# Routing weights spread over the partitions by DMA in place of a selection matmul, in an eight-core mixture-of-experts and attention kernel

### What does this kernel compute?

```python
x = x + 0.5 * ffn(layernorm(x))       # x: 16 sequences of 512 tokens of 128 features, float32
x = x + attention(layernorm(x))       # 16 heads of 64, causal, rotary
x = x + 0.5 * ffn(layernorm(x))       # the same weights as before

def ffn(x):
    scores = sigmoid(x @ gate_w.T)                      # 32 experts
    choice = scores + gate_bias
    masked = choice where its group of 8 experts is among the best 2 of 4 groups, else 0
    topk_idx = top_k(masked, 8)
    topk_w = scores[topk_idx]; topk_w = topk_w / (topk_w.sum() + 1e-20) * 2.5
    outs[e] = (silu(x @ expert_gate[e].T) * (x @ expert_up[e].T)) @ expert_down[e].T    # inner size 64
    shared = (silu(x @ shared_gate.T) * (x @ shared_up.T)) @ shared_down.T              # inner size 128
    return sum of topk_w[e] * outs[e] over the 8 chosen experts + shared
```

### What does the change do?

The weights stay float32. They are transposed to 32 x 512, copied to one SBUF tile, stored to a DRAM scratch once in a turn, and read back for each pair by two DMAs that broadcast one row of 512 to 64 partitions each, into a ring of four SBUF tiles. VectorE weighs with that tile. The selection matrix, its matmuls and the split into three parts are gone. All these transfers are issued by SyncE, in the order shown; the load of weights `n` waits until weighing `n - 4` is done (`hidden_up`). Routing of the second sequence in turn 0 is done up to two steps earlier, the transposes of the weights too, and weighing in turns 2 and 3 begins a step later. The diff, cut to its core:

```diff
@@ -70,7 +70,8 @@
 LAG = 2
 DOWN_LAG = 3
-FIRST_WEIGHTED = {0: 9, 2: 5, 3: 4}
+FIRST_WEIGHTED = {0: 9, 1: 3, 2: 6, 3: 5}
+WEIGHT_TILES = 4
 RING = 8
 PARTS = 4
...
@@ -81,7 +82,8 @@
 POOL_CHUNK = 3
 CHUNK_STEPS = (0, 1, 2, 3, 12, 13, 14, 15)
-W_T_AT = ((0, FIRST_WEIGHTED[0] - 1), (1, LAG), (2, FIRST_WEIGHTED[2] - 1), (3, FIRST_WEIGHTED[3] - 1))
+W_T_AT = ((0, 6), (1, 0), (2, 3), (3, 2))
+WEIGHTS_FIRST = 8
 START_AT = (28, 30, 32, 34, 36)
 VALUES_AT = (30, 32, 35, 37)
...
@@ -136,10 +138,6 @@
     c["center"] = (np.eye(P) - 1.0 / P).astype(np.float32)
     c["ident16"] = bf16_bits(np.eye(P))
-    sel = np.zeros((SPLIT * E, PAIRS, 2, I), np.float32)
-    for r in range(SPLIT * E):
-        sel[r, (r % E) // 2, (r % E) % 2, :] = 1.0
-    c["sel_expert"] = bf16_bits(sel.reshape(SPLIT * E, PAIRS * P))
     sel = np.zeros((NH, HP, 2, D), np.float32)
     for r in range(NH):
         if r % HEAD_ROWS < HEADS:
...
@@ -276,7 +273,8 @@
             return m if m < HP else m - 3 if m > HP + 3 else 0
         NE, NG = SUB * E, SUB * GROUPS
-        w_t = [sb(f"w_t{i}", [SPLIT * E, T], BF16) for i in range(2)]
+        w_t = sb("w_t", [E, T])
+        weights = [sb(f"weights{i}", [P, T]) for i in range(WEIGHT_TILES)]
         zero_fix, logit, inv_logit, silu_logit, score, choice = (
             sb(n, [P, NE]) for n in ("zero_fix", "logit", "inv_logit", "silu_logit", "score", "choice"))
         hi4, lo4 = sb("hi4", [P, NG, 4]), sb("lo4", [P, NG, 4])
...
@@ -412,6 +411,19 @@
                     a, b = CHUNKS[c]
                     sp.dma_start(stage[:, a * STEP_COLS:b * STEP_COLS],
                                  dram["w_ffn"][:, a * STEP_COLS:b * STEP_COLS]).then_inc(staged[c], 16)
+
+                def spread_weights(n):
+
+                    r, p = divmod(n, PAIRS)
+                    if p == 0:
+                        sp.wait_ge(w_t_up, r + 1)
+                        sp.dma_start(w_t_dram[r * E:(r + 1) * E, :], w_t[:]).then_inc(w_t_stored, 16)
+                        sp.wait_ge(w_t_stored, 16 * (r + 1))
+                    need(sp, hidden_up, n - WEIGHT_TILES + 1)
+                    for e in range(2):
+                        at = r * E + 2 * p + e
+                        sp.dma_start(weights[n % WEIGHT_TILES][e * I:(e + 1) * I, :],
+                                     w_t_dram[at:at + 1, :].broadcast_to([I, T])).then_inc(weights_in[n % WEIGHT_TILES], 16)
                 sp.dma_start(x_tile(0), dram["x"][:, 0:T]).then_inc(x_loaded[0], 16)
                 for name in FIRST:
...
@@ -431,6 +443,8 @@
                 sp.dma_start(rot[0][:], dram["rot_q"]).then_inc(rot_in, 16)
                 sp.dma_start(rot[1][:], dram["rot_k"]).then_inc(rot_in, 16)
+                for n in range(WEIGHTS_FIRST):
+                    spread_weights(n)
                 sp.wait_ge(chunk_hi, len(CHUNKS))
                 sp.wait_ge(chunk_lo, len(CHUNKS))
                 for i in range(len(W_PIECES)):
...
@@ -438,12 +452,19 @@
                 for a, b in BACK:
                     sp.dma_start(w_saved_dram[:, a * W_STEP:b * W_STEP],
                                  w[:, a * W_STEP:b * W_STEP].bitcast(F32)).then_inc(w_saved, 16)
+                for n in range(WEIGHTS_FIRST, SEQS * PAIRS):
+                    spread_weights(n)
                 sp.wait_ge(w_saved, 16 * len(BACK))
                 pieces = [(s * T, (s + 1) * T) for s in range(SEQS - 1)]
                 pieces += [((SEQS - 1) * T + i * T // 2, (SEQS - 1) * T + (i + 1) * T // 2) for i in range(2)]
+                for n in range(SEQS * PAIRS, (TURNS - 1) * PAIRS + WEIGHTS_FIRST):
+                    spread_weights(n)
                 for i, (a, b) in enumerate(pieces):
+                    if i == 1:
+                        for n in range((TURNS - 1) * PAIRS + WEIGHTS_FIRST, TURNS * PAIRS):
+                            spread_weights(n)
                     sp.wait_ge(tile_done, SEQS + i + 1)
                     sp.dma_start(out_dram[:, a:b], x[:, a:b]).then_inc(stored, 16)
                 sp.wait_ge(stored, 16 * len(pieces))
...
@@ -505,12 +526,12 @@
                     last.then_inc(logits_ps, 1)
                 def w_t_mm(r):
-                    pe.wait_ge(split_up, r + 1)
+                    pe.wait_ge(norm_up, r + 1)
                     if r == 2:
                         pe.wait_ge(one_up, SEQS * HP)
                     for j in range(SUB):
-                        last = nc.tensor.transpose(w_t_ps(r)[:, j * P:(j + 1) * P], w_split[:, j, :], ident16[:])
+                        last = nc.tensor.transpose(w_t_ps(r)[:, j * P:(j + 1) * P], w_norm[:, j * E:(j + 1) * E], ident[:])
                     last.then_inc(w_t_in_ps, 1)
...
@@ -540,18 +561,6 @@
                     xs = [part[:] for part in xn_parts[g % 2]]
                     mm3(up_ps[k % 2][:], [w_ffn(p, 1, i) for i in range(2)], xs).then_inc(up_up, 1)
-                def wbc_mm(k):
-                    g, p = divmod(k, STEPS)
-                    if p == 1:
-
-                        pe.wait_ge(w_t_up, g + 1)
-                        if g == SEQS:
-                            pe.wait_ge(o_up, ALL_HEADS)
-
-                    need(pe, hidden_up, routed(k) - 1)
-                    nc.tensor.matmul(wbc_ps[:], sel_expert[:, (p - 1) * P:p * P], w_t[g % 2][:],
-                                     start=True, stop=True).then_inc(wbc_up, 1)
-
                 def down_mm(k):
                     g, q = divmod(k, STEPS)
                     pe.wait_ge(hi_up, k + 1)
...
@@ -574,13 +583,10 @@
                 def ffn_step(k, own, layer):
                     g, p = divmod(k, STEPS) if own else (None, None)
-                    weighted = [j for j in at_step(hidden_step, k, layer) if j % STEPS > 0]
                     if own and k not in GATES_AHEAD:
                         gate_mm(k)
                     if (g, p) == (1, 9):
                         rstd_mm(2)
-                    for j in weighted[:-1]:
-                        wbc_mm(j)
                     if 0 in layer and k in START_AT:
                         first_projection(START_AT.index(k))
                     if g == 2:
...
@@ -593,21 +599,16 @@
                         w_t_mm(g)
                     downs = at_step(down_step, k, layer)
-                    downs_first = len(downs) if len(weighted) > 1 else 0
-                    for j in downs[:downs_first]:
-                        down_mm(j)
-                    for j in weighted[-1:]:
-                        wbc_mm(j)
-                    for j in downs[downs_first:]:
+                    for j in downs:
                         down_mm(j)
                     if g == 0:
                         if p == 2:
                             center_mm(1)
                         if p == 4:
                             var_mm(1)
+                        if p == 7:
+                            rstd_mm(1)
                         if p == 9:
-                            rstd_mm(1)
-                        if p == 11:
                             logits_mm(1)
                     if g == 1:
                         if p == LAG + DOWN_LAG:
...
@@ -878,8 +879,8 @@
                 def take_w_t(r):
                     act.wait_ge(w_t_in_ps, r + 1)
-                    need(act, wbc_up, (r - 1) * PAIRS)
-                    copy(w_t[r % 2][:], w_t_ps(r)[:, 0:T]).then_inc(w_t_up, 1)
+                    need(act, w_t_stored, 16 * r)
+                    copy(w_t[:], w_t_ps(r)).then_inc(w_t_up, 1)
                 def chunk_high(c):
                     act.wait_ge(staged[c], 16)
...
@@ -918,9 +919,9 @@
                             chunk_high(5)
                         if p == 3:
                             center_out(1)
+                        if p == 10:
+                            act_of_logits(1)
                         if p == 12:
-                            act_of_logits(1)
-                        if p == 14:
                             xn_high(1)
                     if g == 1:
                         if p == 3:
...
@@ -1116,7 +1117,7 @@
                 def ffn_step(k, own, layer):
                     g, p = divmod(k, STEPS) if own else (None, None)
-                    if (g, p) == (0, STEPS - 1):
+                    if (g, p) == (0, 14):
                         mask_groups(1)
                     if (g, p) == (3, 0):
                         mask_groups(3)
...
@@ -1131,9 +1132,9 @@
                         if p == 5:
                             rstd_step(1)
                             diag_step(1)
-                        if p == 13:
+                        if p == 11:
                             scores_of(1)
-                        if p == 14:
+                        if p == 12:
                             xn_low(1)
                     if g == 1:
                         if p == 7:
...
@@ -1255,7 +1256,7 @@
             @block.vector
             def _(dve):
-                LINKS = 20
+                LINKS = 18
                 tt = nc.vector.tensor_tensor
```

(47 more changed lines are left out.)

### What did one profiled run look like?

The page is one execution under the profiler, slowest core; times in us unless marked ns, Lnnn a source line. Parts: engine busy times, 40 slices in busy tenths (PEclk is TensorE's granted clock), DMA queues, the critical chain, the costliest instruction groups (busy, mean ns, idle before and its releaser), DMA issues.

```text
span 460.4 us, 6533 instructions; the slowest of 8 cores (453.7 to 460.4 us)
## 1 busy us (share of the span) xinstructions
PE 425.6 (92%) x2078; PEld 306.7 (67%) x2078; DVE 328.9 (71%) x705; ACT 290.9 (63%) x659; POOL 275.0 (60%) x227
## 2 busy tenths in 40 slices
PE   6868969999889999999999999999998699987997
PEld 3545647767556777777777777776866457765774
DVE  1596788758877677677787777777358984697555
ACT  3533542655547788798878888888668545443543
POOL 1362683567763657768676678876721757562652
PEclk9998997999999999999999999999789999998999
DMA  7909920000000000000000000104130021000000
GB/s 173 312 20 323 370 72 1 2 0 1 0 1 1 1 0 1 0 2 0 2 0 3 0 1 13 57 2 171 48 159 1 1 99 39 0 1 1 23 3 23
DMA packets 4866, 22.21 MB, mean 48 GB/s; under 512 B 1056, under 2 KB 1824, under 8 KB 4064
## 3 DMA queue, kind: packets, MB, share of 16 engines
q1 hardware_dynamic: 4256, 15.11, 10.0%
q0 software_dynamic: 576, 6.68, 4.0%
HBM read 14.58 MB, written 7.21 MB: 47 GB/s over the span
## 4 chain that ended last, share of the span: by engine, by line
PE 61%; DVE 9%; issue 4%; POOL 3%; ACT 2%; DVEq 0%; POOLq 0%; ACTq 0%
PE gate_or_scores L455 9%; PE up_or_transposed L668 7%; PE gate_or_scores L456 5%; PE gate_or_scores L457 5%; PE weights_or_heads L680 4%; PE weights_or_heads L682 4%; PE gate_or_scores L658 3%; PE out_ps L455 2%; PE out_ps L456 2%; PE out_ps L457 2%; PE qk_ps L455 2%; PE weights_or_heads L552 2%; PE qk_ps L457 1%; PE qk_ps L456 1%; PE up_or_transposed L457 1%
## 5 line engine op out<-in xcount | busy, mean ns | idle before, releaser
L1492 DVE TENSOR_REDUCE neg_max<-gate_or_scores 128x1 f32<-128x384 f32 (+1 forms) x127 | 58.7, 484 | 53.2 <-PE gate_or_scores L658 53.1
L967 ACT ACTIVATE stage<-gate_or_scores,neg_max 128x384 f32<-128x384 f32 (+1 forms) x127 | 66.5, 527 | 8.7 <-DVE neg_max L1492 5.7
L975 ACT CAST e_cols_hi<-up_or_transposed 128x512 fp32r<-128x512 f32 (+1 forms) x96 | 49.2, 515 | 32.3 <-PE up_or_transposed L668 28.8
L1089 POOL TENSOR_TENSOR hidden_lo<-hidden,hidden_hi 128x512 fp32r<-128x512 f32 x35 | 45.3, 1294 | 35.5 <-ACT hidden_hi L906 34.7
L901 ACT ACTIVATE hidden<-gate_or_scores 128x512 f32<-128x512 f32 x47 | 28.0, 596 | 46.9 <-PE gate_or_scores L457 46.9
L1500 DVE TENSOR_TENSOR e_cols_lo<-up_or_transposed,e_cols_hi 128x512 fp32r<-128x512 f32 (+1 forms) x96 | 54.0, 590 | 4.2 <-ACT e_cols_hi L975 4.2
L668 PE MATMUL up_or_transposed<-ident,stage 128*128 128x128 f32 x320 | 52.2, 279 | 0.5 <-ACT stage L967 0.5
L455 PE MATMUL gate_or_scores<-k_hi,q_hi 64*128 64x384 f32 (+1 forms) x127 | 49.5, 390 | 0.3 <-ACT stage L967 0.3
L1437 DVE TENSOR_TENSOR hidden<-hidden,up_or_transposed 128x512 f32<-128x512 f32 x47 | 32.0, 684 | 23.7 <-PE up_or_transposed L457 20.3
L680 PE MATMUL weights_or_heads<-e_cols_hi,w 128*128 128x512 f32 (+3 forms) x128 | 46.7, 365 | 1.1 <-ACT o_rest L991 0.5
L1174 POOL TENSOR_TENSOR rotated<-by_cos,swapped 128x512 f32<-128x512 f32 x32 | 42.2, 1319 | 2.5
(11 more groups left out here) (256 smaller groups left out, 1155.2 us busy)
## 6 DMA issues: line engine op xcount, KB each, us to landing
w_split_scratch<-w SPq DMA_DIRECT2D x1, 2304.0 KB, 13.2
w<-w_split_scratch POOLq DMA_DIRECT2D x1, 2304.0 KB, 8.2
stage<-in_w_attn SPq DMA_DIRECT2D x4, 512.0 KB, 5.7
w_split_scratch<-w SPq DMA_DIRECT2D x1, 1920.0 KB, 20.8
w<-w_split_scratch POOLq DMA_DIRECT2D x1, 1920.0 KB, 7.3
stage<-in_w_ffn SPq DMA_DIRECT2D x2, 768.0 KB, 11.8
w_split_scratch<-w SPq DMA_DIRECT2D x1, 1536.0 KB, 24.0
w<-w_split_scratch POOLq DMA_DIRECT2D x1, 1536.0 KB, 7.7
```

What stands on the lines that cost most here:

```text
L967: last = nc.scalar.activation(e_rows[n % 2][:, P_AT[j]:P_AT[j] + (j + 1) * P], s_bank(n, group)[:, S_AT[j]:S_AT[j] + (j + 1) * P], ACT.Exp ...
L975: copy(e_cols[n % 2][0][:, lo:hi], t_bank(n, part)[:, 0:hi - lo]).then_inc(t_hi_up, 1)
L1089: tt(lo[:], hidden_at(k)[:], hi[:].bitcast(F32), ALU.subtract).then_inc(lo_up, 1)
L1492: last = nc.vector.tensor_reduce(neg_max[n % 2][:, j:j + 1], s_bank(n, group)[:, S_AT[j]:S_AT[j] + (j + 1) * P], AX.X, ALU.max, negate=True)
```

### How long did it take before?

| what | value |
|---|---|
| time, median of 3 runs | 459.55 us (457.9 to 461.07) |
| span of the profiled execution (slowest core, core 6) | 460.4 us; the cores span 453.7 to 460.4 us |
| busy share PE, PEld, DVE, ACT, POOL | 92%, 67%, 71%, 63%, 60% |
| granted TensorE clock, mean of core 6 | 0.974 |
| the 64 selection matmuls (L552) | 25.2 us busy, 394 ns each |
| start to start of two 512-column matmuls in a row (61.59 and 61.82 us) | 0.23 us |
| the 64 weighings (L1411) | 0.68 us each |
| split of hidden values on GpSimd (L1089) | 1.29 us each |
| chain that ended last, by engine | PE 61%, DVE 9%, issue 4%, POOL 3%, ACT 2% |

### What happened to the run time?

New time over old: 1.0738, so slower.

The changed kernel takes 494.02 us (491.31 to 495.19) against 460.31 us (457.9 to 461.25) beside it: ratio 1.0738, 95% interval 1.0687 to 1.079. It is slower by 7.4%, or 34 us. In a few executions of some of these kernels the cores of one die ran at a lower clock and took longer; every ratio here leaves those out.

What follows compares the result with a forecast made beforehand. The prediction took TensorE to set the pace in most expert steps, with VectorE stopping it in places. From 459.5 us it added 14 us lost in turn 0 and took off 7 us for matmuls: 466.5 us, between 457 and 476.

Steps and rivals of the forecast that it cites:

- a stop behind the saves: Turn 0, SyncE queue: the ninth weighing's load queues behind weight pieces and saves; VectorE, soon TensorE, stands still 20 us.
- an old idle stretch: Turn 0: TensorE's 4.24 us idle at 69.72 us come back, as second-sequence routing moves ahead of the stop.
- the queue's order: SyncE queue, turn 0: weight pieces and saves wait behind weight 8's load, start near 48 us, end near 75.5 us.
- The way to the other side: Turn 0: small loads overtake the saves, only 2 us lost, 11 us come off: 451 us; faster by over 1%, 0.08.
- a multiply of two SBUF operands waits out a GpSimd operation: Weighing on VectorE: reading SBUF alone, it will often wait for GpSimd's split (1.29 us).
- VectorE's slack of about 1 us a step: Expert steps: VectorE has about 1 us to spare in a step, so 7 of 11 us are kept.
- 7 of the 11 us for the matmuls: Turns 1 to 3: 48 removed selection matmuls at 0.23 us make 11 us, of which 7 are kept.
- the term: Turns 1 to 3: the saving kept from the removed selection matmuls, entered in the sum as - 7 us.

### Why was the prediction wrong?

The direction was right (slower), and so was the main event, a stop behind the saves. The size was not: 466.5 us were forecast, at most 476, and 494 us came. No error made up for another; the misses add up.

**The main cause of the outcome.** Two costs exceed the saving, and each was measured by changing it alone. Without the store and the broadcast loads ("no transfers" below; the loads of the attention weights and the saves stay), and with an operand still in PSUM, the kernel ran at 0.986 of the time before; what that leaves is the matmuls gone and the steps moved, which were not told apart. With the operand in SBUF it ran at 1.0225, and with the transfers as well, the kernel as changed, at 1.0738. At 460 us that is 6 us saved, then 17 us (an estimate from the two intervals: 14 to 20) lost to the SBUF operand, then 24 us lost to the transfers, 34 us net.

The lengths of the stages, each a median of the eight cores of one profiled execution, in us, show where:

| kernel | turn 0 | turn 1 and attention | turn 2 | turn 3 |
|---|---|---|---|---|
| before | 85.4 | 257.0 | 77.6 | 32.0 |
| no transfers, PSUM operand | 82.2 | 260.2 | 75.1 | 29.6 |
| no transfers, SBUF operand | 86.4 | 261.0 | 80.2 | 32.3 |
| changed | 108.7 | 260.8 | 83.9 | 32.3 |

By these medians, and not by the times of the slowest core, the same three come to 5 us saved, 13 us for the operand and 26 us for the transfers.

**Turn 0: the stop nearly right, the net loss too small.** The prediction let the 8.8 MB of attention weights and saves delay the ninth weighing by 20 us, and took 6 us off for an old idle stretch and the matmuls, 14 us net. Turn 0 became 23.3 us longer. Of this the transfers are 22.3 us, near the 20. The matmuls and moved steps gave 3.2 us and not 6, and the SBUF operand, which the sum did not charge to turn 0, cost 4.2 us. On the slowest core the block began at 52.93 us and ended at 84.9 us, where 48 and 75.5 us had been worked out, and the weighing behind it waited 20.69 us and ran at 86.17 us, 30 us later than before. Two things made it later. The fourth weighing came at 50.53 us and not at 47.03 us: the first began at 45.89 us and not at 42.68 us, of which 1.12 us are a wait for its load and the rest is there without transfers too (44.72 us). And the block took 32.0 us where it had taken 27.5 us. Why it was slower (332 GB/s between 60 and 85 us, 357 before between 46 and 60 us) was not tried.

**One queue in order: only half of it.** The prediction gave the queue's order as the reason. With the block issued from ScalarE's queue at 39.5 us the kernel took 498.45 us and the first weighing waited 14.98 us. With the block cut into 21 transfers between the loads, on the one queue, it took 479.06 us, and turn 0 took 91.2 us (median of the eight cores), 4.8 us more than without transfers. So the cost came from a block that fills the 16 DMA engines just when small loads are due, on either queue, and not from the sum of the bytes. A block on the other queue that starts no earlier than in the changed kernel was not tried. The way to the other side that the prediction named, small loads overtaking the saves, did not occur.

**The second operand in SBUF: the step that failed.** The prediction saw from a row of the kernel before that a multiply of two SBUF operands waits out a GpSimd operation, and then held that VectorE's slack of about 1 us a step would take most of it, so that 7 of the 11 us for the matmuls would be kept in turns 1 to 3. With transfers left out, these turns and the attention took 376.7 us against 369.7 us before (medians of the eight cores, from the end of turn 0 to the end of the span): the term was +7 us and not -7, which is 14 of the 27.5 us that the forecast missed. With the PSUM operand they took 367.9 us, so the operand cost 8.8 us there, and the 11 us for the matmuls were worth 1.8 us. In the run that changed only this operand in the kernel before, the time rose by 3.5%, 16 us.

The slack of an engine on its own was the wrong measure. The weighing (0.6 us from its start to the next operation) and the split (1.29 us) now exclude each other. By an estimate from these figures, a step with two pairs needs 2 x (0.6 + 1.29) = 3.8 us of the two engines, where its 12 matmuls of 0.23 us last 2.8 us. And the weighing lies on a chain, VectorE to ScalarE's high part to GpSimd's low part to the down product. Between the two kernels without transfers, TensorE's idle time grew from 38.6 us (PSUM operand) to 52.1 us (SBUF operand). Its direct waits for the splits are a small part of what the operand costs. Before and in the changed kernel they are:

```profile
PE out_ps L455 <- POOL hidden_lo L1089: 1.8, 1, 1.8
```

```profile
PE out_ps L476 <- POOL hidden_lo L1090: 5.2, 4, 3.0
```

Which waits carry the rest was not isolated. Turn 3, which has no bulk transfer, shows the cost by itself: 32.3 us with the SBUF operand, 29.6 us with the PSUM operand, 32.0 us in the kernel before. The Trainium skill, SBUF — State Buffer, section "SBUF: two separate sides", states that VectorE and GpSimd share an SBUF port pair as an exclusive lock, taken for the whole instruction, and that a VectorE instruction with two SBUF inputs takes part in it against a GpSimd one that reads SBUF; the traces agree, with 0.68 us from PSUM and 1.71 us from SBUF beside a split.

**The matmuls: worth less than their pitch.** In turns 2 and 3, with the PSUM operand, 32 selection matmuls fewer gave 4.9 us, 0.15 us each. Turn 1 and the attention became 3.2 us longer although turn 1 has 16 matmuls fewer. Core 0 of the kernel before and of the one with the PSUM operand, between 115 and 160 us (PE, PEld, DVE, ACT, POOL busy with counts, granted clock, DMA share, GB/s):

```profile
115.00:160.00 45.00, 41.02 (x211) 28.97 (x209) 34.78 (x70) 29.05 (x72) 26.27 (x20) 1.00 0.00 1
```

```profile
115.00:160.00 45.00, 41.88 (x179) 29.67 (x178) 30.65 (x62) 25.69 (x66) 20.93 (x17) 0.81 0.00 1
```

The granted clock is 1.00 on all eight cores before and 0.81 to 0.89 without the selection matmuls, and core 0 gets through 179 matmuls and not 211. In the 20 us ahead of this stretch TensorE was busy 18.5 us and not 19.2 us. So here the clock took back what the removed matmuls gave; this was read from the rows and not isolated by a run.

**Turn 2: left out of the sum.** A part of the expert weights comes back from DRAM in turn 2, on GpSimd's queue, while the first broadcast loads are due. The changed kernel's timeline:

```profile
397.32 16.91 SPq L425 DMA_DIRECT2D weights<-weights_scratch  x16
398.32 0.59 POOL L1184 DMA_DIRECT2D w<-w_split_scratch  x1
...
409.86 0.69 DVE L1407 TENSOR_TENSOR hidden<-hidden,weights 128x512 f32<-128x512 f32 x1 [5.09 <-DMA weights<-weights_scratch]
```

Turn 2 takes 83.9 us in the changed kernel and 80.2 us in the one without transfers, so the transfers cost 3.7 us there. The prediction had no term for it. That the returning weights hold the loads up was read from these rows and not isolated by a run.

**What else came with the long stop.** The granted clock is 0.66 between 60 and 85 us, when TensorE was busy 2.41 of 25 us, and 0.81 in the 27 us after it. The first matmuls after the stop, at a granted clock of 0.50 (the 1.2 GHz level), have a pitch of 0.43 us against 0.23 us. Before, the stretch from 60 to 87 us had 0.87. This is inside the 23.3 us of turn 0 and was not told apart from it.

### What carries over to other kernels?

When a matmul is replaced by a broadcast load, price the operand's new home as well as the load: an operand that moves from PSUM to SBUF puts VectorE in GpSimd's way, and here that cost more (17 us) than the removed matmuls gave back (6 us). List every bulk transfer that is in flight while small loads are due, on any queue, and cut it into pieces placed between them: here pieces of 384 to 512 KB gave back 15 of 34 us. Price removed matmuls from a run and not by their pitch alone, and look at the granted clock after them. Slack is to be read on the shared resource and on the chain, not on one engine.

### What was not expected of the hardware?

A second queue gave no way around the block. With the block on ScalarE's queue, 64 KB stored from SyncE's idle queue, issued 0.5 us after the first of the block's transfers, held the next load back for 6.9 us, where it takes 1.6 us without the block beside it. And the exclusion works both ways: where the weighing starts first, the split waits. In the changed kernel a weighing began at 428.08 us and a split 0.06 us later took 1.79 us in place of 1.29 us:

```profile
428.08 0.69 DVE L1407 TENSOR_TENSOR hidden<-hidden,weights 128x512 f32<-128x512 f32 x1
428.14 1.79 POOL L1090 TENSOR_TENSOR hidden_lo<-hidden,hidden_hi 128x512 fp32r<-128x512 f32 x1
```
